# Fused edges and maxima, another GpSimd order in the projections, and an expert choice by eight maxima in an eight-core vision tower

### What is the reference?

```python
edge = abs(conv(gray(x), scharr)).sum(axis=1) / 2            # 32 images, (256, 256) each
xq = fake_quant(edge, axis=-1); wq = fake_quant(qkv_w, axis=0)
q, k, v = split(xq @ wq.T + qkv_b)                            # 16 heads of 16
attn = softmax(fake_quant(q) @ fake_quant(k).T * scale)       # fake_quant: min and max of the tensor
o = fake_quant(attn @ fake_quant(v)) @ fake_quant(proj_w, axis=0).T + proj_b
h = layernorm(edge + o)
# routing: the best 2 of 4 groups by the sum of their two best scores, then the best 4 of 16 experts
_, gidx = top_k(group_scores, 2)
masked = where(group_mask, sigmoid(h @ router.T) + e_bias, 0.0)
_, tidx = top_k(masked, 4); tw = scores[tidx] / (scores[tidx].sum() + 1e-20) * 2.5
out = layernorm(h + sum_e combine[t, e] * mlp_e(h) + shared_mlp(h))
```

### What does the change do?

- **Edges.** The addition of the two directions and the maximum per channel are one instruction. TensorE takes the matmuls with the high gray part first and waits for the low part later.
- **Projections.** VectorE's scores of half chunks are interleaved with the values, and GpSimd's differences wait for the same half of the chunk just before. At the start TensorE runs 20 matmuls that only occupy it, then the first chunk with the high weights before the low ones are ready.
- **Attention.** Images 4 and 5 go to the batches (a fourth batch of two images). Scores of the first image use the full 128 rows from head 6 on where they can, with fewer occupying matmuls.
- **Routing.** Two 16-by-16 comparisons and two rank reductions give way to four `max` (eight maxima each), one `memset` and four `match_replace`.

```diff
@@ -33,9 +33,11 @@
...
 BW = 132
-DIRECT = [*range(OWN + 2), B - 2, B - 1]
+NOBODY = -3e38
+CHOSEN = 3e38
+DIRECT = [*range(OWN), B - 2, B - 1]
 LATER = [n for n in range(B) if n not in DIRECT]
-BATCHES = [LATER[8 * b:8 * b + 8] for b in range(3)]
+BATCHES = [LATER[8 * b:8 * b + 8] for b in range(4)]
 HEADS = [2, 1, 0, 3, 2, 0, 1, 3, 2, 1, 0, 3, 2, 1, 0, 3]
@@ -390,17 +391,12 @@
...
                         def edges(i, a):
                             for k in range(KC):
...
                                 dve.wait_ge(s_gx[m], i + 1)
-                                nc.vector.tensor_tensor(hT[:, k, i * CH + a * N:i * CH + a * N + N], gx[m][:, 0, :], gx[m][:, 1, :],
-                                                        ALU.add).then_inc(s_h[m], 1)
-                        def maxes(i, a):
-                            for k in range(KC):
-                                dve.wait_ge(s_h[2 * a + k], i + 1)
-                                nc.vector.reduce_max(cmax[:, k, 2 * i + a:2 * i + a + 1], hT[:, k, i * CH + a * N:i * CH + a * N + N], AXX).then_inc(s_cm, 1)
+                                nc.vector.tensor_tensor_reduce(hT[:, k, i * CH + a * N:i * CH + a * N + N], gx[m][:, 0, :], gx[m][:, 1, :], 1.0, -BIG,
+                                                               ALU.add, ALU.max, cmax[:, k, 2 * i + a:2 * i + a + 1]).then_inc(s_h[m], 1)
@@ -432,25 +428,27 @@
...
                                 grays(i + 1, 1)
-                            maxes(i, 0)
                             if i in beside:
...
                             edges(i, 1)
-                            maxes(i, 1)
                         linked(link)
...
-                            pe.wait_ge(s_gl[a], i + 1)
+                            pe.wait_ge(s_gh[a], i + 1)
                             for k in range(KC):
...
                                 pe.wait_ge(s_h[m], i)
-                                for t in range(2):
-                                    for dx in range(3):
-                                        for q, (x_, w_) in enumerate(((gh, bh), (gl, bh), (gh, bl))):
+                                for q, (x_, w_) in enumerate(((gh, bh), (gh, bl), (gl, bh))):
+                                    if i == 0 and a == 0 and q == 1:
+                                        pe.wait_ge(s_bl, 1)
+                                    if k == 0 and q == 2:
+                                        pe.wait_ge(s_gl[a], i + 1)
+                                    for t in range(2):
+                                        for dx in range(3):
                                             last = nc.tensor.matmul(
@@ -510,16 +508,28 @@
...
                     def _(pe):
+                        keep_clock(nc, 20, pv[3][:, :, :], identb, pint[:, :, :])
                         for n in range(NCH):
...
                             if n == 0:
-                                pe.wait_ge(s_xr0, 1)
+                                for w in (whi, wlo):
+                                    for m in range(4):
+                                        for k in range(KC):
+                                            if w is whi and m == 0:
+                                                pe.wait_ge(s_wh, k + 1)
+                                                if k == 1:
+                                                    pe.wait_ge(s_xr0, 1)
+                                            if w is wlo and m == 0:
+                                                pe.wait_ge(s_wl, k + 1)
+                                            last = nc.tensor.matmul(pq[m][:, :], w[:, k, m * P:(m + 1) * P], xr[a][:, k, :],
+                                                                    start=(k == 0 and w is whi), stop=(k == 1 and w is wlo))
+                                        if w is wlo:
+                                            last.then_inc(s_q[m], 1)
+                                pe.wait_ge(s_wh, 4)
                                 pe.wait_ge(s_wl, 4)
-                            for m in range(4):
-                                if n > 0:
-                                    pe.wait_ge(s_qk, 4 * (n - 1) + m + 1)
+                            for m in range(4 if n > 0 else 0):
+                                pe.wait_ge(s_qk, 4 * (n - 1) + m + 1)
                                 for k in range(KC):
@@ -586,8 +596,7 @@
...
                         link(nc.vector.reduce_max(cm[:, :], cmax[:, :, :], AXX))
-                        link(nc.vector.tensor_scalar(csc[:, :], cm[:, :], 0.0, 1.0 / QMAX, ALU.max, ALU.mult))
-                        nc.vector.tensor_scalar(csc[:, :], csc[:, :], 1e-8, None, ALU.max).then_inc(s_cs, 1)
+                        nc.vector.tensor_scalar(csc[:, :], cm[:, :], 1.0 / QMAX, 1e-8, ALU.mult, ALU.max).then_inc(s_cs, 1)
                         dve.wait_ge(s_cs, 1)
@@ -610,28 +619,35 @@
...
                                                                ALU.add, ALU.max, mx[:, 4 + h, n:n + 1]).then_inc(s_vt, 1)
+                        def least_value(n):
                             dve.wait_ge(s_vt, 2 * n + 2)
-                            nc.vector.tensor_reduce(nmn[:, 4, n:n + 1], vt[a][:, :, :], AXY, ALU.min, negate=True).then_inc(s_mmv, 1)
-                        def scores(n):
-                            for q in range(2):
-                                r = over[n % 2][:, q, :, :]
-                                first, second = (qk[n % QB][:, :, 2 * q + u, :] for u in range(2))
-                                dve.wait_ge(s_over, 2 * n + q + 1)
-                                if n > 0:
-                                    dve.wait_ge(s_mm, 4 * (n - 1) + 2 * q + 1)
-                                nc.vector.tensor_tensor_reduce(unused[q][:, :, :], r, second, 1.0, -BIG, ALU.add, ALU.max,
-                                                               mx[:, 2 * q, n:n + 1]).then_inc(s_mm, 1)
-                                nc.vector.tensor_tensor_reduce(r, r, first, 1.0, -BIG, ALU.subtract, ALU.max,
-                                                               nmn[:, 2 * q, n:n + 1]).then_inc(s_mm, 1)
+                            nc.vector.tensor_reduce(nmn[:, 4, n:n + 1], vt[n % 2][:, :, :], AXY, ALU.min, negate=True).then_inc(s_mmv, 1)
+                        def scores(n, q):
+                            r = over[n % 2][:, q, :, :]
+                            first, second = (qk[n % QB][:, :, 2 * q + u, :] for u in range(2))
+                            dve.wait_ge(s_over, 2 * n + q + 1)
+                            if n > 0:
+                                dve.wait_ge(s_mm, 4 * (n - 1) + 2 * q + 1)
+                            nc.vector.tensor_tensor_reduce(unused[q][:, :, :], r, second, 1.0, -BIG, ALU.add, ALU.max,
+                                                           mx[:, 2 * q, n:n + 1]).then_inc(s_mm, 1)
+                            nc.vector.tensor_tensor_reduce(r, r, first, 1.0, -BIG, ALU.subtract, ALU.max,
+                                                           nmn[:, 2 * q, n:n + 1]).then_inc(s_mm, 1)
                         for n in range(NCH):
-                            if n > 0:
-                                scores(n - 1)
+                            if n == NCH - 1:
+                                scores(n - 1, 1)
+                                scores(n, 0)
                             values(n)
-                        scores(NCH - 1)
+                            if 0 < n < NCH - 1:
+                                scores(n - 1, 1)
+                            least_value(n)
+                            if n < NCH - 1:
+                                scores(n, 0)
+                        scores(NCH - 1, 1)
                         linked(link)
@@ -640,9 +656,9 @@
...
                             first, second = (qk[n % QB][:, :, 2 * q + u, :] for u in range(2))
-                            if n >= 2:
-                                pool.wait_ge(s_mm, 4 * (n - 2) + 2 * q + 2)
+                            if n > 0:
+                                pool.wait_ge(s_mm, 4 * (n - 1) + 2 * q + (2 if n < NCH - 1 else 0))
                             pool.wait_ge(s_qk, 4 * n + 2 * q + 2)
@@ -1005,9 +1020,12 @@
...
                     for c in range(LEAD):
+                        if c >= 6 and HEADS[c] in Q_only:
+                            S_full(0, c)
+                            continue
                         S(0, c)
-                        keep_clock(nc, 2, pST[c % 2][:, 0, :, 0:160], identb, pint[:, :, 0:160])
-                        if c == 11:
+                        keep_clock(nc, 2 if c < 6 else 1, pST[c % 2][:, 0, :, 0:160], identb, pint[:, :, 0:160])
+                        if c == 12:
                             Z(0, 0)
@@ -1662,25 +1676,22 @@
...
                         c(nc.vector.tensor_scalar(gsel[:, :], grank[:, :], 2.0, None, ALU.is_lt))
```

(63 more changed lines are left out.)

### What does the profiler show before the change?

One profiled execution on the slowest core, in us unless ns is written; L12 is line 12 of the kernel. 1 busy time (PEld: TensorE's weight loads), 2 busy tenths in 40 slices (PEclk: granted clock), 3 DMA queues, 4 the chain that ended last, 5 costly groups with the idle time before them and its releaser, 6 DMA issues. The chain is left out here.

```text
span 923.9 us, 19683 instructions; the slowest of 8 cores (919.2 to 923.9 us)
## 1 busy us (share of the span) xinstructions
PE 854.3 (92%) x7471; PEld 540.5 (58%) x7477; DVE 724.3 (78%) x1472; ACT 513.9 (56%) x669; POOL 454.3 (49%) x613
## 2 busy tenths in 40 slices
PE   4999999799979999999999999999997889999996
PEld 4989999688843333333333333333333667777775
DVE  4888787699987899999999999999994554354323
ACT  4444444688711777788888777777774222322221
POOL 5247322478746454567777665555412533223223
PEclk9999999899989999999999999999999799989999
DMA  7845552297652323333322222212101000000000
GB/s 206 212 159 173 179 193 72 84 299 290 262 227 75 108 93 112 127 133 117 102 93 76 81 81 81 82 49 74 47 7 48 0 1 1 1 1 1 23 1 24
DMA packets 26413, 92.28 MB, mean 100 GB/s; under 512 B 3600, under 2 KB 5776, under 8 KB 26192
## 3 DMA queue, kind: packets, MB, share of 16 engines
q1 hardware_dynamic: 26320, 91.01, 29.8%
HBM read 59.68 MB, written 27.26 MB: 94 GB/s over the span
## 5 line engine op out<-in xcount | busy, mean ns | idle before, releaser
L1106 DVE TENSOR_REDUCE neg_max<-pS 128x2 f32<-128x512 f32 x512 | 334.7, 684 | 20.3 <-PE pS L919 6.2
L1050 ACT ACTIVATE probs<-pST,exp_scale 128x1024 f32<-128x1024 f32 x256 | 279.6, 1118 | 104.4 <-PE pST L946 104.1
L980 PE MATMUL pO<-probs,V 128*32 128x256 f32 x2048 | 163.2, 391 | 1.1 <-ACT ot L1057 1.1
L454 PE MATMUL pc<-band_hi,gray_hi 128*128 128x260 f32 x384 | 110.9, 289 | 15.0 <-POOL gray_lo L274 12.9
L1343 POOL TENSOR_TENSOR prod_lo<-raw,prod_hi 128x512 fp32r<-128x512 f32 x36 | 47.6, 1322 | 129.8 <-ACT prod_hi L1414 129.8
L898 PE MATMUL pS<-K,Q 32*128 32x256 bf16 x528 | 102.9, 273 | 8.9 <-DVE neg_max L1106 3.4
L454 PE MATMUL pc<-band_hi,gray_lo 128*128 128x260 f32 x384 | 110.3, 287 | 0.0
L454 PE MATMUL pc<-band_lo,gray_hi 128*128 128x260 f32 x384 | 110.2, 287 | 0.0
L919 PE MATMUL pS<-K 128*128 128x256 bf16 x496 | 96.6, 276 | 10.0 <-DVE neg_max L1106 6.9
L946 PE MATMUL pST<-qT,K 32*128 32x256 bf16 x1024 | 100.1, 272 | 0.0
L898 PEld LDWEIGHTS pS<-K,Q 32*128 32x128 bf16 x528 | 30.8, 92 | 109.0 <-DVE neg_max L1106 65.5
(11 more groups left out here) (290 smaller groups left out, 1916.7 us busy)
## 6 DMA issues: line engine op xcount, KB each, us to landing
xin<-x SPq DMA_DIRECT2D x32, 768.0 KB, 4.7
raw<-qkv_scratch SPq DMA_DIRECT2D x32, 768.0 KB, 5.3
qkv_scratch<-qk SPq DMA_DIRECT2D x16, 1024.0 KB, 5.6
qkv_scratch<-vt SPq DMA_DIRECT2D x16, 512.0 KB, 3.3
K<-Q SPq DMA_DIRECT2D x62, 64.0 KB, 2.0
gate_raw<-gate_t SPq DMA_DIRECT2D x4, 576.0 KB, 6.6
up_raw<-up_t SPq DMA_DIRECT2D x4, 576.0 KB, 6.5
down_raw<-down_t SPq DMA_DIRECT2D x4, 576.0 KB, 6.4
```

The source lines that it names most:

```text
L454: last = nc.tensor.matmul(pc[m][:, :, 126 * t:126 * t + 130], x_[a][:, t, k * P + dx:k * P + dx + P], w_[:, dx, :, 2 - 2 * t:132 - 2 * t], ...
L980: last = nc.tensor.matmul(pO[32 * j:32 * j + 32, g % 2, :], V[r][:, kt, 8 * (g // 2) + 2 * j + g % 2, :], pr_[g % 2][:, j, kt, :], start=( ...
L1050: nc.scalar.activation(pr_[g % 2][:, 2 * h2:2 * h2 + 2, :, :], pST[h2][:, :, :, :], ACT.Exp, scale=esc[:, 0:1]).then_inc(s_exp, 1)
L1106: nc.vector.tensor_reduce(nm[n % 2][:, :, h], pS[c % 2][:, :, :], AXX, ALU.max, negate=True).then_inc(s_red, 1)
```

### How long did it take before?

| what | value |
|---|---|
| median time (lowest to highest of 3) | 926.23 us (924.65 to 926.75) |
| the profiled execution, its time and the span of its slowest core | 925.7 us, 923.9 us |
| TensorE, VectorE, ScalarE, GpSimd busy in the span | 92%, 78%, 56%, 49% |
| 12.93 us | first edge matmul; GpSimd's `gray_lo` released it |
| 100 to 120 us | TensorE busy 20.00 of 20.00 us with 167 matmuls, VectorE 16.42 |
| 160 to 180 us | TensorE 13.13 of 20.00 us, granted clock 0.83 |
| 190 to 270 us | TensorE 74.45 of 80.00 us, VectorE 79.55, GpSimd 59.82, granted clock 0.96, DMA share 0.80 at 285 GB/s |
| 400 to 600 us (attention) | TensorE 190.49 of 200.00 us, VectorE 192.53 |
| 730 to 753 us (first routing) | TensorE 20.50 of 23.00 us, VectorE 16.52, granted clock 0.81 |
| 753 to 921 us (experts) | TensorE 162.08 of 168.00 us, VectorE 70.29 |

### Faster or slower?

Change in run time: -1.2%.

The changed kernel takes 915.73 us (914.17 to 916.38, 4 runs) against 926.49 us before: ratio 0.9881, 95% interval 0.9868 to 0.9895. On a second chip it was 913.95 against 927.51 us, ratio 0.9866 (0.9848 to 0.9885). So 10.8 us are gone. The time lies inside the forecast range of 905 to 917 us, near its upper end, but the gain does not lie where the forecast put it.

The account below looks back on a forecast made before the run. VectorE was taken to set the projections' pace, then TensorE's 5.6 us chunk, and VectorE to bind the attention. Gains of 6.5 (projections), 4.2 (their start), 2 (edges), 0.8 (attention) and 2 (routing) sum to 15.5 us: 910.5 us, range 905 to 917.

Parts of the forecast that it names:

- The projections, forecast 6.5 us: Projections: GpSimd's subtractions beside VectorE's values and minima cut the chunk from 6.01 to TensorE's 5.6 us, 6.5 us in all.
- The edges, forecast 2 us: Edges stage: little gain, TensorE being busy from 100 to 120 us; earlier first matmul 1.3 us, fewer VectorE waits perhaps 1.
- an earlier first matmul: Start of the edges stage: TensorE's first matmul comes earlier, which gives 1.3 us.
- The start of the projections, forecast 4.2 us: Start of the projections: high weights first, fused maxima with shorter scale chain, and occupying matmuls together save 4 to 4.5 us.
- The full clock in the first chunk: First chunk of the projections: the occupying matmuls give TensorE a full clock, saving about 1.5 us.
- The start on high weights: Start of the projections: TensorE no longer waits until 168.08 for all low weights, input being ready at 165.94; saves 2 us.
- the fused maxima and the shorter scale chain: Before the first chunk of the projections: these two together save nearly 1 us.
- The attention, forecast 0.8 us: Attention, bound by VectorE: two images fewer normalized at once and a lighter first image give 0.5 to 1 us.
- The routing, forecast 2 us: Routing: rank reductions shrink from over 5 to about 1.5 us; TensorE being mostly busy around them, about 2 us is saved.
- The rival, slower by a chained wait: Projections: GpSimd's wait for the chunk before's same half chains both engines; chunk 6.9 us, kernel about 931 us; slower: chance 0.02.

### Why the prediction held in its range and missed in its terms

**The cause of the result.** Of the 10.8 us, the largest part, 4.6 us (3.2 to 6.5), comes from the fusion of the edge addition and the channel maximum: with that edit alone the kernel before fell from 926.97 to 922.42 us (ratio 0.9947, 0.9930 to 0.9965). The rest, by marks in the traces of all cores, is the start of the projections (2.3 us), the attention (2.1), the projections (0.9) and the experts (0.5). These four were read from the traces; of the edits behind them only the projections' order was undone by itself, and none was run alone, so their causes are argued and not shown.

**The projections, forecast 6.5 us: the step that failed.** The forecast said that moving GpSimd's subtractions beside VectorE's values and minima would free the scores of their 1.1 us stall, so that a chunk fell from 6.01 to TensorE's 5.6 us. The chunk fell to 5.91 us. The subtractions moved, though their last 0.3 us still met a score, and GpSimd's other instruction, the clamp (0.94 us), came to run beside the scores, and it stalls them as well. The four scores took 0.88, 1.09, 0.79 and 1.08 us where undisturbed ones take 0.69: 1.08 us of stall, 0.79 of it beside the clamp and 0.29 beside the end of the subtractions, against one stall of 1.09 us before. Over all 64 score instructions of a core the stalls came to 19 us instead of 20. With the clamp left out the two long scores went to 0.68 us and the kernel to 907.75 us in one run; TensorE's 5.57 us then set the chunk, as the forecast had said of its 5.6. With the old order put back in the changed kernel it took 912.81 us (ratio 0.9862 to the kernel before, where the changed one has 0.9881 and 0.9866): the reordering is worth nothing measurable. The Trainium skill, SBUF — State Buffer, section "Who interferes with whom", says that a VectorE instruction with two SBUF inputs contends with a GpSimd instruction that reads SBUF; the traces here agree, with 0.40 us lost beside the one-input clamp.

The forecast took the one conflict it saw, with the two-input GpSimd instruction, for the only one. The trace of the kernel before already had the other, in the first chunk of the projections (slowest core, 158 to 180 us): a score that begins during a clamp takes 1.09 us.

```profile
178.94 0.94 POOL L649 TENSOR_SCALAR pair_excess<-pair_excess 128x512 f32<-128x512 f32 x1
...
179.33 1.09 DVE L627 CUSTOM_DVE_ANT_1 pair_excess<-pair_excess,qk 128x512 f32<-128x512 f32 x1
```

It also multiplied one chunk by 16. The chunks are not alike. In the kernel before, six of the first ones took VectorE between 6.0 and 7.9 us, from one minimum of the values to the next, and the new order shortened all but the first (7.1) to 5.91; but it added one wait for a store (0.8 to 3.6 us on seven of the eight cores) and a last chunk of 9.6 us instead of 4.9. At the end it had a price in clock. With the old order, in the kernel before and put back in the changed one, TensorE stood 0.77 us before the attention on every core; with the new one, where VectorE's last scores end later than TensorE's occupying matmuls, it stood 3.9 to 5.7 us. From 262 to 285 us the granted clock was then 0.85 to 0.88, against 0.98 to 1.00 with the old order put back, and the way from the end of the projections to the first attention maxima was 7.9 us instead of 7.3.

**The edges, forecast 2 us, measured 4.6 (5.5 by the marks): mis-sized.** The forecast took 100 to 120 us, where TensorE was full, for the whole stage. Between 40 and 60 us it was busy for 18.19 of 20 us with 147 matmuls, with one hole of 1.77 us that ended on VectorE's edges; with the fusion alone it was 20.00 us and 167 matmuls. The other half of that term, 1.3 us for an earlier first matmul, fell: with the earlier start added to the fusion the kernel took 922.29 instead of 922.42 us, and TensorE waited for the next images instead (1.5 us in the median of the cores, 3.75 us on one core of the changed kernel).

**The start of the projections, forecast 4.2 us, measured 2.3.** From the start of the scale chain to the first values it went from 11.4 to 9.1 us. The full clock in the first chunk came about as forecast (1.5 us): from the first matmul to the first values it took 5.01 us instead of 6.66. The start on high weights was to give 2 us and the fused maxima and the shorter scale chain nearly 1. Together they gave 0.7 us after the start of the chain, 0.2 of it by the chain's one instruction less, since the 20 occupying matmuls held TensorE for 4.48 us, until 165.2, while the input was ready at 163.49. What the fused maxima save lies before that mark and is counted with the edges.

**The attention, forecast 0.8 us, measured 2.1.** The first 14 score reductions took 10.7 us instead of 11.8, so that about half of it is the first image; the other half lies later and was not isolated.

**The routing, forecast 2 us, measured 0.5.** The chain shrank as forecast, from over 5 to 1.25 us, and the first weights were used 1.5 us sooner after the first expert matmul (17.25 to 15.71 us, medians). More could not come: in the kernel before, TensorE, which by its program order takes the combine weights only after the fourth expert, had waited only 0.70 us for them. About 1 us was given back between there and the end; why was not found.

**The rival, slower by a chained wait**, did not come: GpSimd's wait for the same half of the chunk before left 0.63 us of idle time before its subtraction, and the steady chunk was 5.91 us and not 6.9.

That the time lies in the range is in part luck. The terms for the projections, the start and the routing were too large by 9 us together (5.6, 1.9 and 1.5), those for the edges and the attention too small by 5 (3.5 and 1.3), so that the forecast gain of 15.5 us became 11.3 by the marks and 10.8 in the kernel's time.

### What carries over to other kernels?

When two engines exclude each other, moving one instruction out of the other's way helps only if nothing else of that engine takes its place: add up all that the two run in a period, by the durations of undisturbed instructions, before a reordering is credited with the stall. A stall that one engine's instruction puts on another can be found in the trace before: look for every duration above that of the same instruction undisturbed, in the first and last rounds of a loop too. Judge a stage by all its stretches and not by its fullest, since a hole of 2 us is what a change off the critical engine can win. Matmuls that only occupy TensorE need their end compared with the moment when the real work is ready.

### What did the runs show of the hardware?

A one-input GpSimd `tensor_scalar` on 512 elements per partition delays a VectorE instruction with two SBUF inputs as a two-input one does: 0.68 us alone, 1.08 us when the clamp had begun 0.40 us before it, 1.78 us when a subtraction had begun 0.45 us before it, and in both cases the VectorE instruction ended 0.55 us after the GpSimd one. It goes the other way too: a clamp begun during a score instruction is recorded with 0.94 us and one beside none with 0.62 us, a subtraction with 1.68 and 1.29 us. VectorE's instruction that reads the values from PSUM and its one-input minimum ran at 0.68 and 1.21 us beside GpSimd's subtraction, not delayed.

In the routing, four `max` instructions (eight maxima each, of 16 elements per partition) took 0.40 us together, and one replacement 0.17 us with 0.08 us for its loading, so that choosing four of sixteen for 512 tokens cost 1.25 us where the comparisons and rank reductions took over 5.

On a core of the changed kernel whose TensorE stood 3.93 us before the attention, 18 occupying matmuls took 6.44 us at a mean granted clock of 0.71 (272 to 281 us), where 17 in the kernel before had taken 4.06 us at full clock. Work meant to hold the clock ran at its lower level for part of the time, and it delayed the first scores: their input was ready at 277.44 us, and they began at 278.92.
